# Every second full-row matmul left out of a ring of maxima, and expert loops written out

## What was changed

In the ring of maxima the full-row matmul is issued only for even turns. In `expert_sum` the hardware loop, the copy of the weights by GpSimd and its semaphores go; the experts are written out one after the other and read `w_all`, which arrives in lots. The second product and the additions of an expert follow two units behind its first product, so that they stand between the next expert's units. In layer 0 the shared expert comes first, and the first 8 units of TensorE and 7 of VectorE are put into the router, one unit of VectorE before every second turn of its 16.

```diff
                             if i < 24:
-
-                                eng.matmul(slot[:, 0:BANK], kh[:, 0:P], kh[:, 0:BANK], start=True, stop=True)
+                                if i % 2 == 0:
+
+                                    eng.matmul(slot[:, 0:BANK], kh[:, 0:P], kh[:, 0:BANK], start=True, stop=True)
...
-    uses = 2 * FC
+    uses, LAG = 2 * FC, 2
+    order = [(first + i) % E for i in range(E)]
+    n_units = E * uses
+    lots = [(0, 1)] + [(a, min(a + 4, E)) for a in range(1, E, 4)]
...
+    def outputs_due(v):
+
+        for e in range(E):
+            for hf in range(2):
+                at = e * uses + (hf + 1) * FC - 1 + LAG
+                if at == v or (v == n_units - 1 and at > v):
+                    yield e, hf
...
-                eng.dma_start(w_all[:, :, :], weights).then_inc(loaded, 16)
+                for i, (a, b) in enumerate(lots):
+                    for e in sorted(order[a:b]):
+                        eng.dma_start(w_all[:, e, :], weights[:, e, :]).then_inc(loaded[i], 16)
...
-                with eng.Fori(0, E) as e:
-                    eng.wait_ge(used, e + 1)
-                    eng.tensor_copy(w_s[:, :], w_all[:, e, :]).then_inc(staged, 1)
...
+                def unit(v):
+                    e, u = divmod(v, uses)
+                    hf, c = divmod(u, FC)
+                    a, b = lots[lot_of(e)]
+                    if u == 0:
+                        eng.wait_ge(loaded[lot_of(e)], 16 * (b - a))
+                    if v >= 2:
+                        eng.wait_ge(hid_ready, v - 1)
+                    for k in range(2 if glu else 1):
+                        o = k * F + c * P
+                        mm = eng.matmul(gu[:, v % 2, k, :], w_all[:, order[e], o:o + P],
+                                        env.XT[:, hf * BANK:(hf + 1) * BANK], start=True, stop=True)
+                    mm.then_inc(gu_full, 1)
+
+                def output(e, hf):
+                    eng.wait_ge(hid_ready, e * uses + (hf + 1) * FC)
+                    if e > 0:
+                        eng.wait_ge(y_done, 8 * (e - 1) + 4 * hf + 4)
+                    for q in range(4):
                         for c in range(FC):
...
-                    eng.wait_ge(y_done, 8 * e + 8)
-                    eng.sem_inc(used, 1)
...
+                aside = steps()
+                r["tensor"](eng, aside, early + 1)
+                for _ in aside:
+                    pass
                 norm_tensor(ph, eng, n)
...
-            for _ in range(cap // 8):
+            for turn in range(cap // 8):
+
+                if turn % 2 == 0 and turn // 2 <= n_aside and turn > 0:
+                    next(aside)
                 chain.did(eng.max(m8[:, :], wT[:, :]))
...
-    expert_sum(env, "l0f", E + 1, 256, True, router, t["l0f_w"])
+    expert_sum(env, "l0f", E + 1, 256, True, router, t["l0f_w"], first=E, early=7)
```

More of the change, by code:

```diff
@@ L2409, in l2_attn, with expert_sum @@
         token_attention(env, "l2a", d ** -0.5, tok, t["l2a_wo4"], causal=False)
-def expert_sum(env, tag, E, F, glu, router, weights, biases=None, route_n=0):
+def expert_sum(env, tag, E, F, glu, router, weights, biases=None, first=0, early=0):
     nc = env.nc
@@ L2420, in expert_sum @@
     cols = (2 if glu else 1) * F + FC * D
-    uses = 2 * FC
+    uses, LAG = 2 * FC, 2
+    order = [(first + i) % E for i in range(E)]
+    n_units = E * uses
+    lots = [(0, 1)] + [(a, min(a + 4, E)) for a in range(1, E, 4)]
+    lot_of = lambda e: next(i for i, (a, b) in enumerate(lots) if a <= e < b)
+    def outputs_due(v):
[4 more added lines that the diff above has]
+                    yield e, hf
     with Phase(env, tag) as ph:
         w_all = ph.sb("w_all", [P, E, cols])
-        w_s = ph.sb("w_s", [P, cols])
         hid = ph.sb("hid", [P, 2, FC, BANK])
@@ L2430, in expert_sum @@
         n = norm_buffers(ph, misc)
-        loaded, staged, used = ph.sem("loaded"), ph.sem("staged"), ph.sem("used")
+        loaded, b_loaded = [ph.sem(f"loaded{i}") for i in range(len(lots))], ph.sem("b_loaded")
         gu_full, act_ready, hid_ready = ph.sem("gu_full"), ph.sem("act_ready"), ph.sem("hid_ready")
@@ L2436, in expert_sum @@
             b1_all = ph.sb("b1_all", [P, E])
-            b1_s = ph.sb("b1_s", [P, 1])
-        r = router(ph, misc, w_ready, loaded)
-        n_load = 1 + (biases is not None)
+        r = router(ph, misc, w_ready, b_loaded)
         with nc.Block() as block:
@@ L2445, in _ @@
                 if biases is not None:
-                    eng.dma_start(b1_all[:, :], biases).then_inc(loaded, 16)
-                eng.dma_start(w_all[:, :, :], weights).then_inc(loaded, 16)
+                    eng.dma_start(b1_all[:, :], biases).then_inc(b_loaded, 16)
+                for i, (a, b) in enumerate(lots):
+                    for e in sorted(order[a:b]):
+                        eng.dma_start(w_all[:, e, :], weights[:, e, :]).then_inc(loaded[i], 16)
             @block.gpsimd
@@ L2450, in _ @@
             def _(eng):
-                eng.sem_inc(used, 1)
                 r["gpsimd"](eng)
-                eng.wait_ge(loaded, 16 * n_load)
-                with eng.Fori(0, E) as e:
-                    eng.wait_ge(used, e + 1)
-                    eng.tensor_copy(w_s[:, :], w_all[:, e, :]).then_inc(staged, 1)
-                    if biases is not None:
-                        eng.tensor_copy(b1_s[:, :], b1_all[:, bass.ds(e, 1)]).then_inc(staged, 1)
             @block.tensor
             def _(eng):
-                r["tensor"](eng)
@@ L2463, in _ @@
[L2463 to L2466, removed]
-                        for c in range(FC):
[L2468 to L2483, removed]
-                    eng.wait_ge(y_done, 8 * e + 8)
-                    eng.sem_inc(used, 1)
@@ new lines, in output @@
+                def output(e, hf):
[3 more added lines that the diff above has]
+                    for q in range(4):
+                        for c in range(FC):
+                            o = cols - FC * D + c * D
+                            mm = eng.matmul(yo[:, hf, q * P:(q + 1) * P], hid[:, hf, c, q * P:(q + 1) * P],
+                                            w_all[:, order[e], o:o + D], start=(c == 0), stop=(c == FC - 1))
+                    mm.then_inc(y_full, 1)
@@ L2486, in _, with steps @@
+                def steps():
+                    for v in range(n_units):
+                        unit(v)
+                        for e, hf in outputs_due(v):
+                            output(e, hf)
+                        yield
+                aside = steps()
+                r["tensor"](eng, aside, early + 1)
+                for _ in aside:
+                    pass
                 norm_tensor(ph, eng, n)
@@ L2490, in _ @@
                 r["scalar"](eng)
[L2491 to L2502, removed]
+                if biases is not None:
+                    eng.wait_ge(b_loaded, 16)
+                for v in range(n_units):
+                    e, u = divmod(v, uses)
+                    hf, c = divmod(u, FC)
+                    eng.wait_ge(gu_full, v + 1)
+                    if glu:
+                        if v >= 2:
+                            eng.wait_ge(hid_ready, v - 1)
+                        eng.activation(act[:, v % 2, :], gu[:, v % 2, 0, :], ACT.Gelu).then_inc(act_ready, 1)
+                    else:
+                        if e > 0:
+                            eng.wait_ge(y_full, 2 * (e - 1) + hf + 1)
+                        eng.activation(hid[:, hf, c, :], gu[:, v % 2, 0, :], ACT.Relu,
+                                       bias=b1_all[:, order[e]:order[e] + 1]).then_inc(hid_ready, 1)
                 norm_scalar(ph, eng, n)
@@ L2507, in _, with add @@
                 chain = Chain(eng, vec)
-                r["vector"](eng, chain)
-                eng.wait_ge(w_ready, 1)
[L2510 to L2523, removed]
+                def add(e, hf):
+                    eng.wait_ge(y_full, 2 * e + hf + 1)
+                    if e > 0:
+                        eng.wait_ge(y_done, 8 * (e - 1) + 4 * hf + 4)
+                    for q in range(4):
+                        tt = hf * 4 + q
+                        x = env.X[:, tt, :]
+                        eng.scalar_tensor_tensor(x, yo[:, hf, q * P:(q + 1) * P], r["w"][:, tt, order[e]:order[e] + 1],
+                                                 x, ALU.mult, ALU.add).then_inc(y_done, 1)
@@ new lines, in steps @@
+                def steps():
+                    for v in range(n_units):
+                        e, u = divmod(v, uses)
+                        hf, c = divmod(u, FC)
+                        if glu:
+                            eng.wait_ge(act_ready, v + 1)
+                            if e > 0:
+                                eng.wait_ge(y_full, 2 * (e - 1) + hf + 1)
+                            eng.tensor_tensor(hid[:, hf, c, :], act[:, v % 2, :], gu[:, v % 2, 1, :],
+                                              ALU.mult).then_inc(hid_ready, 1)
```

(17 more changed lines are left out.)

## The program it belongs to

```python
# layer 0, cross-attention: 16 heads of 8 columns, 1024 queries, 6404 keys
attn = jnp.einsum('bhqd,bhkd->bhqk', q, k) * scale
attn = jnp.clip(attn, -CLAMP, CLAMP)
attn = jax.nn.softmax(attn, axis=-1)
x = jnp.einsum('bhqk,bhkd->bqhd', attn, v).reshape(B, Nq, Cq)
return x @ Wo + bo

# layer 0, experts: 16 of width 256, each takes its 128 best tokens, and one shared expert
logits = jnp.einsum('bsd,ed->bse', hidden_states, gate_w)
scores = jax.nn.softmax(logits, axis=-1).transpose(0, 2, 1)
topk_w, topk_idx = jax.lax.top_k(scores, cap)
...
h = jax.nn.gelu(g, approximate=False) * u
eo = jnp.einsum('becf,edf->becd', h, Wd) * topk_w[..., None]
```

## Baseline

| what | us |
|---|---|
| median of 3 runs | 8261.68 |
| the profiled execution: time | 8258.71 |
| the profiled execution: span | 8256.9 |
| TensorE matmul busy | 7085.1 |
| VectorE busy | 5368.8 |
| ScalarE busy | 3438.1 |
| GpSimd busy | 3058.7 |
| the 768 overwritten matmuls, first to last start | 839.5 to 2098.4 |
| last score tile of that cross-attention starts | 2154.1 |
| layer 0: router's first matmul, first expert matmul, last expert matmul | 2170.67, 2223.68, 2456.5 |
| layer 1: first and last expert matmul | 3966.5, 4073.9 |
| layer 3: first and last expert matmul | 8192.7, 8244.2 |
| TensorE idle before the last matmuls of the router of layer 0 | 44.26 |

### Profiler output for the unedited kernel

The page is one execution under the profiler, slowest core; times in us unless marked ns, Lnnn a source line. Parts: engine busy times, 40 slices in busy tenths (PEclk is TensorE's granted clock), DMA queues, the critical chain, the costliest instruction groups (busy, mean ns, idle before and its releaser), DMA issues. The chain is left out here.

```text
span 8256.9 us, 110776 instructions
## 1 busy us (share of the span) xinstructions
PE 7085.1 (86%) x38895; PEld 3121.9 (38%) x38895; DVE 5368.8 (65%) x8319; ACT 3438.1 (42%) x5970; POOL 3058.7 (37%) x2426
## 2 busy tenths in 40 slices
PE   7998899999678799999697999999999956676855
PEld 6786222222243343443322434443344321222344
DVE  4554888888434466666474666666666667888744
ACT  2332577777322244444253444444444421222421
POOL 1110000000000188888102888888888932000000
PEclk9998899999797899999898999999999977788956
DMA  1000000000000111010001110111011000000000
GB/s 34 2 2 9 10 9 8 7 9 4 33 1 10 28 30 43 14 42 1 20 7 28 30 43 17 41 30 43 27 30 38 5 11 3 1 0 0 0 4 12
DMA packets 64501, 141.19 MB, mean 17 GB/s; under 512 B 18265, under 2 KB 33057, under 8 KB 59394
## 3 DMA queue, kind: packets, MB, share of 16 engines
q1 hardware_dynamic: 63586, 134.00, 6.3%
q10 hardware_dynamic: 384, 0.39, 0.0%
HBM read 77.88 MB, written 33.95 MB: 14 GB/s over the span
## 5 line engine op out<-in xcount | busy, mean ns | idle before, releaser
L1043 POOL TENSOR_TENSOR l2x_acc<-l2x_acc,l2x_PR 128x512 f32<-128x512 f32 (+1 forms) x1430 | 1840.1, 1320 | 248.5 <-ACT l2x_PR L1282 243.7
L1282 ACT ACTIVATE l2x_PR<-l2x_ring_b 128x512 f32<-128x512 f32 x1632 | 910.6, 598 | 1040.9 <-PE l2x_ring_b L1155 1032.8
L1369 DVE TENSOR_REDUCE l2x_mx<-l2x_ring_a 128x1 f32<-128x1024 f32 x768 | 907.1, 1219 | 352.6 <-PE l2x_ring_a L1112 337.4
L1747 ACT ACTIVATE l0xs_PR<-l0xs_ring_b 128x512 f32<-128x512 f32 x1632 | 886.2, 596 | 436.5 <-PE l0xs_ring_b L1656 430.9
L1779 DVE TENSOR_REDUCE l0xs_mx<-l0xs_ring_a 128x1 f32<-128x1024 f32 x768 | 906.3, 1220 | 237.1 <-PE l0xs_ring_a L1627 231.2
L1043 POOL TENSOR_TENSOR l1x_acc<-l1x_acc,l1x_PR 128x512 f32<-128x512 f32 x710 | 914.4, 1322 | 120.6 <-ACT l1x_PR L1282 118.4
L1166 PE MATMUL l2x_oacc<-l2x_PR,l2x_V 128*64 128x512 f32 x3264 | 780.8, 603 | 0.0
L1282 ACT ACTIVATE l1x_PR<-l1x_ring_b 128x512 f32<-128x512 f32 x816 | 453.6, 598 | 542.8 <-PE l1x_ring_b L1155 538.8
L1155 PE MATMUL l2x_ring_b<-l2x_qb,l2x_kb_ones 66*128 66x512 f16 x1632 | 622.0, 381 | 0.0
L1154 PE MATMUL l2x_ring_b<-l2x_qa,l2x_ka 128*128 128x512 f16 x1632 | 621.0, 381 | 0.4 <-ACT l2x_PR L1282 0.4
L2456 POOL COPY l0f_w_s<-l0f_w_all 128x768 f32 x17 | 14.0, 822 | 1634.3 <-DMA l0f_w_all<-in_l0f_w 1391.9
(11 more groups left out here) (809 smaller groups left out, 11686.8 us busy)
## 6 DMA issues: line engine op xcount, KB each, us to landing
l2x_ka<-l2x_k_parts SPq DMA_DIRECT2D x28, 816.0 KB
l2x_k_parts<-l2x_stage SPq DMA_DIRECT2D x84, 256.0 KB
l2x_kb_ones<-l2x_k_parts SPq DMA_DIRECT2D x14, 816.0 KB
l1x_ka<-l1x_k_parts SPq DMA_DIRECT2D x12, 816.0 KB
l1x_k_parts<-l1x_stage SPq DMA_DIRECT2D x36, 256.0 KB
l0f_w_all<-in_l0f_w SPq DMA_DIRECT2D x1, 6528.0 KB, 18.3
l1x_kb_ones<-l1x_k_parts SPq DMA_DIRECT2D x6, 816.0 KB
l1x_ka<-l1x_stage SPq DMA_DIRECT2D x24, 128.0 KB
```

The costliest lines, as they stand in the source:

```text
L1043: eng.tensor_tensor(to, to, pr, ALU.add).then_inc(summed, 1)
L1282: eng.activation(PR[:, k % NP_, :], ring_b[:, k % RB, :], ACT.Exp, scale=scale).then_inc(e_ready, 1)
L1369: eng.tensor_reduce(m[:, tt, c:c + 1], slot[:, :], AX.X, ALU.max).then_inc(a_free, 1)
L1747: eng.activation(PR[:, k % NP_, :], ring_b[:, k % RB, :], ACT.Exp, scale=scale).then_inc(e_ready, 1)
```

## Expected

TensorE was taken to set the pace in both changed places, with VectorE close behind in the cross-attention. 8261.7 less 70 (85 less 15 for the clock) and 95 for the experts gave 8097 us, range 8030 to 8190.

## Measured

The kernel now needs 33.4% more time.

The kernel after takes 11031.56 us, the median of 4 runs (11005.05 to 11061.01), beside 8265.9 us for the kernel before in 4 runs (8258.61 to 8294.39). The ratio is 1.3338, with a 95% interval from 1.3291 to 1.3386: a third slower. The profiled execution has a span of 11059.3 us, 2802.4 us more than before.

What follows compares the result with a forecast made beforehand.

Steps and rivals of the forecast that it cites:

- the sum: Whole kernel: 8261.7 us less 70 for the first cross-attention and 95 for the experts gives 8097 us.
- 95 for the experts: Expert loops of layers 0, 1 and 3: together 87 to 100 us less, taken as 95.
- The strongest way to slower: First cross-attention: clock 0.50 half the time, 127 us lost, some 300 added, about 8400 us; slower by over 0.2%: 0.11.
- The gain of the first cross-attention: First cross-attention, 1260 us stage: 384 of 768 overwritten matmuls go; the stage gains 70 us after clock drops.
- The 85: First cross-attention: of at most 127 us TensorE time saved, 85 us counted, as VectorE comes close and keeps its gaps.
- The term for the clock: First cross-attention: some short clock drops more between opening and steady part, worth 15 us in all.
- the danger: First cross-attention: the clock, 0.50 in the opening and tail, may drop when full-row matmuls are left out.
- The wait after each expert: Expert loops: TensorE's 2.41 us wait vanishes when written out; 16 x 2.4 = 38 us in layer 0, 17 in layer 1.
- 20 forecast: Layer 3's experts: they take 6.2 us for about 3.7 of TensorE work, so 20 us gained.
- 50 was forecast: Layer 0's experts: loop wait gone, units moved into the router, first expert sooner at full clock; 50 us gained.
- The units inside the router: Layer 0's router, TensorE idle 44 us: seven units moved in, 16 us less TensorE work behind, about 7 more VectorE work.
- the loop's term: Layer 0's expert loop: written out, nothing of the wait stays, 16 x 2.4 = 38 us.

## Afterwards

### Why the prediction was wrong

The main cause of the measured outcome is not the engines' work in the changed parts. The change adds the shared expert of layer 0 first instead of last; this rounds the running sum X differently, a near tie between a 32nd and a 33rd score in layer 3's cross-attention is no longer separated by the threshold between them, and a branch of the kernel runs the exact form of that cross-attention in addition. That stage takes the 32 best scores of each query as those above a threshold, and a test sets a flag where this isn't certain. The exact form stood for 2892 us more between the flag and the next stage. The kernel before with nothing changed but this order took 11154.33 us, beside 8261.42 to 8325.21 for the kernel before itself; the kernel after with the old order, and without the units moved into the router, took 8159.1; the kernel after with the comparisons for near ties made always true took 8133.38. The bits of X themselves weren't compared: that the order acts through rounding is concluded from these runs, and which query's scores are the near tie stays open.

- The step that failed is the sum, 8261.7 less 70 us for the first cross-attention and 95 for the experts, 8097 us. It took for granted that all stages outside the two changed places keep their time, and did not look for a stage that depends on values. The measured time is 11031.56, and the stage that it left out, the exact cross-attention of layer 3, takes 2893 us. Reordering a sum was treated as free, and whether the branch was taken was never asked, though it stands in the source and a stage of the source without a single row in the trace would have pointed to it.
- The strongest way to slower was said to be the clock of the first cross-attention, with a time of about 8400 us. The clock did fall there, but the stage as a whole still became 28.2 us shorter. The way that happened was not among those weighed.
- The gain of the first cross-attention was put at 70 us: 85 from TensorE's time, less 15 for the clock. With every second of the overwritten matmuls left out of the kernel before, and nothing else changed, the stage took 28.8 us less. The 85 was near: in 100 us in which the clock was 1.00 with and without them, VectorE was busy 86.41 us instead of 80.31, and 1260 us at that pace would be 89 us shorter (an estimate from this one stretch). The term for the clock was the one mis-sized: 0.90 to 0.98 instead of 0.99 to 1.00 cost about 60 us by the same estimate (89 less the 28.8), four times the 15. That the clock can be 0.50 in this stage (its opening and its tail had shown it) was rightly called the danger, but the 15 us had no row behind them. The Trainium skill, in "TensorE: Matmul & The Clock Gate", Part 1, has it that the throttled state is the default and that activity releases it. The trace of the kernel before agrees that there is a lower level, 0.50; but in the opening of this stage the clock was at it in a stretch in which TensorE was busy for 7.36 of 8 us.
- The wait after each expert was to vanish: 2.41 us of 13.1. It did; the expert that took 13.12 us takes 10.44, where 10.6 was forecast. Layer 1 gained 21.1 us (17 forecast), layer 3 21.0 (20 forecast).
- Layer 0 gained 65.3 us where 50 was forecast. The units inside the router gave 12 of them, as forecast (50 less the 38 of the loop); the loop itself gave 54 with the shared expert last, not 38, so the loop's term was too small. It counted the wait of 2.41 us alone, on a short expert: the mean of 14 experts before was 13.58 us, as every third one had its first product at about 8.75 us instead of 7.13 and the clock in the loop was 0.96. After, it is 1.00 and every expert there takes 10.44, which is 3.14 us less for each of 17.
- Without the exact stage the change takes 8133 us. That lies inside the range of 8030 to 8190, in part by luck: the experts gained 107 us where 95 was forecast and the cross-attention 28 where 70 was, and the two misses are set against each other. The missing term that decided the outcome is one, and it is 2893 us long.

### What to carry to other kernels

Before timing a change, ask whether it keeps the bits, and if not, what in the kernel branches on values: a fast path with an exact one behind it can turn a reordered sum into a third more run time. Look in the trace for stages of the source that have no row; each is a cost that may come back. A test for near ties that sends the whole input to the slow path is a risk by itself: whatever changes the rounding may set its flag.

A matmul whose result nobody reads can pay back a part of its time in clock. Here, with every second one left out, the first cross-attention ran 7.6% faster where the clock was 1.00, and its clock then fell to between 0.90 and 0.98, so that only 28.8 of 1320.1 us were left as the gain. Such a sum is read by the stretch, with the progress of an engine whose work didn't change as the yardstick.

### What the runs showed of the hardware that had not been expected

The first attention, whose code no kernel here changes, did not take the same time in every execution: the first matmul of the stage behind it started at 838.7, 839.5, 840.3 and 840.9 us in four traces, at 864.2 in that with the shared expert last, and at 886.3 in that of the kernel after. In the latter two stretches have the clock at 0.50: from 120 to 160 us, and again from 360 to 400, TensorE is busy for all of the 40 us and does 256 matmuls, where the kernel before does 442 from 120 to 160 us at 1.00. The trace with 864.2 has one such stretch (0.50 from 240 to 280 us, 283 matmuls). All three begin in the same piece of code, matmuls of 64 rows that write l0a_ps (near 111 and 350 us in the kernel after, near 240 in the other); the kernel before passes the same matmuls, near 111 us, at 1.00. The trace with 838.7 is of the kernel after with the near ties left out of its test, so the same code runs up to there, and it has no such stretch. So the change doesn't bring them, though they are about 46.8 us of the profiled time of after; what starts one was not found. They may be a part of the spread between runs of one kernel, which no trace of the other executions can show.

One maximum of eight over 6404 columns took VectorE 6829 ns, and one replacement 6814: 1.07 ns for each column, so the exact choice of the best 32 among so many is paid by the full length at every turn.
